# Layer norm, attention and mixture of experts in one pass: a reordered beginning, ScalarE's silu for seven of 34 expert units, and the five steps without a unit placed later

## The edit

1. The gate of the first seven units (m < 7) is taken by one ACT instruction, `Silu`, and the VectorE pass `gated` is left out for them; the second pass multiplies by 1.0 in place of 0.5. ACT's function for the short instruction that loads a table ahead is Silu in place of Tanh, and an Exp one follows after unit 6.
2. Both transposes of x come before the first projections; the low half of the attention weights is made in three pieces in place of two; the keys' and queries' stacking is spread over steps -2, -1 and 0; the four late projections (the second half's keys and queries) run two in each of steps 0 and 1 through two banks, in place of one in each of steps 0 to 3 through one bank; the two late rotations on POOL go to steps 1 and 2 (from 1 and 3), the roundings to steps 4 and 5 (from 3 and 5), their remainders to steps 4 and 5 (from 4 and 6). Parts of the first routing move by one or two steps.
3. The routing weights are turned at steps 2 and 14 (from 1 and 13), and the weighing starts at step 6 (from 5).
4. The steps without a unit are 24, 26, 28, 30 and 32 in place of 7, 9, 11, 13 and 15. The unit of steps 7 to 24 is thereby up to five units further on.

```diff
--- before.py
+++ after.py
@@ -56,14 +56,15 @@
 
 BACK = 5
 UNITS_AHEAD = 2
-UNIT_SKIPS = (7, 9, 11, 13, 15)
-WEIGH_FROM = 5
+UNIT_SKIPS = (24, 26, 28, 30, 32)
+WEIGH_FROM = 6
+SILUS = 7
 SPLIT_LEAD = 2
 EARLY_SPLITS = 2
 WARM_FIRST, WARM_VAR, WARM_SHIFT = 8, 3, 2
 ROUTE_LATE = {"open": 5, "eight": 6, "groups": 8, "four": 9, "chosen": 10, "share": 11}
-TURN_WEIGHTS = 1, 13
-LATE_ROUND, LATE_REST = (3, 5), (4, 6)
+TURN_WEIGHTS = 2, 14
+LATE_ROUND, LATE_REST = (4, 5), (4, 5)
 ROUTING = 19
 WIDE_SLOTS = 3
 CHAIN = 11
@@ -116,6 +117,8 @@
         while down_step.count(d) >= 2:
             d += 1
         down_step.append(d)
+    assert unit_step[SILUS - 1] < BACK
+    ungated = lambda m: max(0, m - SILUS)
     for m in range(CHAIN, MU):
         assert down_step[m - CHAIN] < unit_step[m], (m, down_step[m - CHAIN], unit_step[m])
 
@@ -401,7 +404,7 @@
                 for _, n in uses_gated(s):
                     put_max(n)
                 if s == 1:
-                    sp.wait_ge(stack_kept, 2)
+                    sp.wait_ge(stack_kept, 3)
                     sp.dma_start(raw(K4[MROW:P:QUAD, :, T:2 * T]), raw(K4[MROW:P:QUAD, :, 0:T])).then_inc(k_ones, 16)
                 for i in range(NT):
                     if s == TURN_WEIGHTS[i] + 1:
@@ -473,8 +476,8 @@
                     w1, w2 = wa_cols(col * D, D)
                     out = MSB[:, col, :]
                     pe.matmul(out, w1, x1, start=True, stop=False)
-                    if col == 0:
-                        pe.wait_ge(wa2_done, 1)
+                    if col in (0, 2):
+                        pe.wait_ge(wa2_done, 1 + col // 2)
                     pe.matmul(out, w2, x1, start=False, stop=False)
                     if col == 0:
                         pe.wait_ge(x2_done, 1)
@@ -482,29 +485,26 @@
 
             def project_late(col):
 
-                if col == 0:
-                    pe.wait_ge(v_ready, 2 * NT)
-                wait(pe, late_done, col)
+                wait(pe, late_done, col - 1)
                 x1, x2 = x_cols(T, 2 * T)
                 w1, w2 = wa_cols(col * D, D)
-                product(YB[:, :], w1, w2, x1, x2).then_inc(proj_done, 1)
-
-            def stack_up(n):
-
-                if n == 0:
+                product(VB[col % 2][:, :], w1, w2, x1, x2).then_inc(proj_done, 1)
+
+            def stack_up(n, pair):
+
+                if n == 0 and pair == 0:
                     pe.wait_ge(sel_set, 6)
                 pe.wait_ge(qk2_done, n + 1)
-                for pair in range(2):
-                    if n:
-                        pe.wait_ge(stack_kept, pair + 1)
-                    else:
-                        pe.wait_ge(sum_done, pair + 1)
-                    for part, src in ((2 * n, qk1), (2 * n + 1, qk2)):
-                        for g in (2 * pair, 2 * pair + 1):
-                            r = QUAD * g
-                            last = pe.matmul(MSB[:, g, :], sel[r:r + QUAD, part].rearrange("p h t d -> p (h t d)"), src[r:r + QUAD, n, :],
-                                             start=(part % 2 == 0), stop=(part % 2 == 1))
-                    last.then_inc(stack_done, 1)
+                if n:
+                    pe.wait_ge(stack_kept, 2 * pair + 1)
+                else:
+                    pe.wait_ge(sum_done, pair + 1)
+                for part, src in ((2 * n, qk1), (2 * n + 1, qk2)):
+                    for g in (2 * pair, 2 * pair + 1):
+                        r = QUAD * g
+                        last = pe.matmul(MSB[:, g, :], sel[r:r + QUAD, part].rearrange("p h t d -> p (h t d)"), src[r:r + QUAD, n, :],
+                                         start=(part % 2 == 0), stop=(part % 2 == 1))
+                last.then_inc(stack_done, 1)
 
             def turn(use, emit):
 
@@ -512,8 +512,6 @@
                 emit(use[1]).then_inc(misc_done, 1)
 
             def weights(i):
-                if i == 0:
-                    pe.wait_ge(v_ready, 2 * NT)
                 pe.wait_ge(routed, (i + 1) * ROUTING)
                 for a in range(NA):
                     last = pe.transpose(MB[0:E, a * P:(a + 1) * P], wgt[:, i * NA + a, :], ident)
@@ -525,7 +523,7 @@
                     u, hp = divmod(p, 2)
                     b, g = divmod(u, GROUPS)
                     if p in (0, 4):
-                        pe.wait_ge(stack_kept, 3 + p // 4)
+                        pe.wait_ge(stack_kept, 2 + p // 2)
                     if p == PSTEPS // 2:
                         for n in range(2):
                             pe.wait_ge(stack_in[n], 16 * GH * PARTS)
@@ -568,6 +566,8 @@
                 return last
 
             def turn_max(u):
+                if u == 0:
+                    pe.wait_ge(late_done, 4)
                 pe.wait_ge(mx_used, 2 * (u + 1))
                 return pe.transpose(MB[:, 0:P], MX[:, u % 2, :], ident)
 
@@ -604,7 +604,9 @@
                 product(out[:, :], wm[:, kind, 0, e], wm[:, kind, 1, e], x1, x2).then_inc(done, 1)
 
             def gate(m):
-                wait(pe, a_done, m)
+                if m:
+                    pe.wait_ge(t_done, min(m, SILUS))
+                wait(pe, a_done, ungated(m))
                 first(m, 0, GB, g_done)
 
             def up(m):
@@ -617,7 +619,6 @@
                 i, e = ORDER[m]
                 if m == 0:
                     pe.wait_ge(wd_in, 16)
-                    pe.wait_ge(late_done, 4)
                 if m == LAST_OF[0] + 1:
                     pe.wait_ge(y_done, 1)
                 if e == 0:
@@ -634,11 +635,11 @@
             warm(WARM_SHIFT)
             pe.wait_ge(id_in, 16)
             turn_x(0)
+            turn_x(1)
             pe.wait_ge(wa1_done, 1)
             project(0)
-            turn_x(1)
             project(1)
-            pe.wait_ge(wa2_done, 2)
+            pe.wait_ge(wa2_done, 3)
             values_in(0)
             for s in STEPS:
                 m = unit_at.get(s)
@@ -652,21 +653,28 @@
                     attention(p, k)
                 for use in uses_scored(s):
                     turn(use, values)
+                if s == -2:
+                    stack_up(0, 0)
+                    stack_up(0, 1)
+                if s == -1:
+                    stack_up(1, 0)
                 if m is not None:
                     up(m)
-                if s < 0:
-                    stack_up(s + 2)
                 if s == -1:
                     values_in(1)
-                if 0 <= s < 4:
-                    project_late(s)
+                if s == 0:
+                    stack_up(1, 1)
+                    pe.wait_ge(v_ready, 2 * NT)
+                if s in (0, 1):
+                    project_late(2 * s)
+                    project_late(2 * s + 1)
                 for use in uses_upped(s):
                     turn(use, turn_out)
                 for m in downs_at(s):
                     down(m)
                 for use in uses_last(s):
                     turn(use, TURNS[use[0]])
-            pe.wait_ge(a_done, MU)
+            pe.wait_ge(a_done, ungated(MU))
             turn_y(NT - 1, GB).then_inc(y_turned, 1)
 
         @block.scalar
@@ -696,16 +704,16 @@
             def keep_late(col):
 
                 act.wait_ge(proj_done, 4 + col + 1)
-                act.activation(late[:, col, :], YB[:, :], ACT.Identity, bias=bias[:, col:col + 1]).then_inc(late_done, 1)
-
-            def keep_stack(n):
-
-                for g in range(0, GROUPS, 2):
-                    act.wait_ge(stack_done, 2 * n + g // 2 + 1)
-                    if n:
-                        act.activation(Q4[:, g:g + 2, 0:T], MSB[:, g:g + 2, :], ACT.Copy).then_inc(stack_kept, 1)
-                    else:
-                        act.activation(K4[:, g:g + 2, 0:T], MSB[:, g:g + 2, :], ACT.Identity, bias=tab[:, C_ONE:C_ONE + 1]).then_inc(stack_kept, 1)
+                act.activation(late[:, col, :], VB[col % 2][:, :], ACT.Identity, bias=bias[:, col:col + 1]).then_inc(late_done, 1)
+
+            def keep_stack(n, pair):
+
+                g = 2 * pair
+                act.wait_ge(stack_done, 2 * n + pair + 1)
+                if n:
+                    act.activation(Q4[:, g:g + 2, 0:T], MSB[:, g:g + 2, :], ACT.Copy).then_inc(stack_kept, 1)
+                else:
+                    act.activation(K4[:, g:g + 2, 0:T], MSB[:, g:g + 2, :], ACT.Identity, bias=tab[:, C_ONE:C_ONE + 1]).then_inc(stack_kept, 1)
 
             def read(use, out, src, func=ACT.Copy, **kw):
                 act.wait_ge(misc_done, misc[use] + 1)
@@ -746,7 +754,10 @@
                 wait(act, d_done, m - CHAIN + 1)
                 if m < 2:
                     act.wait_ge(xt_done, NT)
-                act.activation(chain[:, m % CHAIN, :], GB[:, :], ACT.Tanh, scale=0.5).then_inc(t_done, 1)
+                if m < SILUS:
+                    act.activation(chain[:, m % CHAIN, :], GB[:, :], ACT.Silu).then_inc(t_done, 1)
+                else:
```

(56 more changed lines are left out.)

## What the kernel has to compute

```python
xn = layernorm(x)                                  # x: (32, 256, 128)
q, k, v = xn @ Wq.T + bq, xn @ Wk.T + bk, xn @ Wv.T + bv      # 16 heads of 8
attn = softmax(rope(q) @ rope(k).T / sqrt(8)) @ v @ Wo.T + bo
scores = sigmoid(xn @ router_w.T)                  # 32 experts
# 4 groups of 8: the two best groups, in them the best 4 of scores + router_bias
w = 2.5 * scores[best4] / scores[best4].sum()
mixed  = sum over best4 of w * ((silu(xn @ gate_w.T) * (xn @ up_w.T)) @ down_w.T)   # inner 64
shared = (silu(xn @ sg.T) * (xn @ su.T)) @ sd.T    # inner 128
y = x + attn + mixed + shared
```

## Baseline

| | |
|---|---|
| median of 3 runs | 185.56 us (184.19 to 187.22) |
| the profiled execution's own time | 182.83 us |
| its span, slowest core | 181.3 us (other cores from 172.9) |
| PE busy | 155.9 us, 86% |
| DVE busy | 115.1 us, 63% |
| ACT busy | 84.6 us, 47% |
| POOL busy | 71.1 us, 39% |
| mean granted clock, slowest core | 0.959 |

### Its profile

How to read it: one execution, slowest core, us unless ns; L and a number is a source line. 1 busy time by engine, 2 the same in 40 slices (tenths; PEclk the granted TensorE clock), 3 DMA queues, 4 the chain that set the end, 5 groups by cost and what they waited for, 6 DMA issues and landing times.

```text
span 181.3 us, 3543 instructions; the slowest of 8 cores (172.9 to 181.3 us)
## 1 busy us (share of the span) xinstructions
PE 155.9 (86%) x970; PEld 91.4 (50%) x970; DVE 115.1 (63%) x261; ACT 84.6 (47%) x154; POOL 71.1 (39%) x80
## 2 busy tenths in 40 slices
PE   6687859689689994298789999999999999999982
PEld 5475637455364452144535656555555565555531
DVE  0555988697896588047456876696776679435412
ACT  3042967446551633035756644654344553446320
POOL 2221541455999910542144522522325232352200
PEclk9969999999969999759999999999999999999998
DMA  3899000003965699845203140430404244000001
GB/s 119 200 356 324 34 10 3 0 0 75 216 175 151 97 106 149 222 111 168 66 17 84 38 117 6 114 107 14 116 9 112 64 114 117 5 0 0 2 4 58
DMA packets 9223, 16.67 MB, mean 92 GB/s; under 512 B 1444, under 2 KB 2340, under 8 KB 9076
## 3 DMA queue, kind: packets, MB, share of 16 engines
q1 hardware_dynamic: 8772, 15.88, 35.9%
q10 hardware_dynamic: 432, 0.56, 1.2%
HBM read 14.63 MB, written 1.70 MB: 90 GB/s over the span
## 4 chain that ended last, share of the span: by engine, by line
PE 61%; DMA 10%; issue 7%; DVE 6%; SPq 5%; POOL 4%; ACT 4%; DVEq 0%; POOLq 0%; ACTq 0%
PE YB L627 12%; PE MB L566 8%; DMA WB<-wide 7%; PE UB L437 6%; PE MSB L546 5%; PE GB L437 4%; PE GB L438 3%; PE GB L439 3%; PE UB L438 3%; PE UB L439 3%; DMA x_all<-x 3%; PE MB L433 2%; SPq L353 2%; PE MB L576 2%; PE MB L572 2%
## 5 line engine op out<-in xcount | busy, mean ns | idle before, releaser
L846 POOL TENSOR_TENSOR chain<-chain,WB 128x512 f32<-128x512 f32 x32 | 40.7, 1279 | 57.3 <-DVE chain L1022 47.0
L987 DVE TENSOR_REDUCE MX<-MSB 128x4 f32<-128x1024 f32 x32 | 39.0, 1220 | 6.9 <-PE MSB L546 6.9
L1016 DVE SCALAR_TENSOR_TENSOR chain<-chain,GB 128x512 f32<-128x512 f32 x34 | 23.3, 686 | 31.3 <-ACT chain L749 31.3
L736 ACT ACTIVATE PT<-MSB 128x1024 f32<-128x1024 f32 x32 | 32.6, 1020 | 20.3 <-PE MSB L551 15.6
L627 PE MATMUL YB<-chain,wd 128*128 128x512 f32 x68 | 35.4, 613 | 5.6 <-POOL chain L846 5.6
L749 ACT ACTIVATE chain<-GB 128x512 f32<-128x512 f32 x34 | 20.3, 598 | 40.2 <-PE GB L439 39.9
L437 PE MATMUL GB<-xs,wm 128*128 128x512 f32 x34 | 21.6, 636 | 4.6 <-DVE chain L1016 3.3
L1022 DVE SCALAR_TENSOR_TENSOR chain<-chain,UB 128x512 f32<-128x512 f32 x34 | 23.2, 683 | 2.1 <-PE UB L439 1.9
L546 PE MATMUL MSB<-K,Q 24*128 24x256 f32 x128 | 16.7, 337 | 1.3 <-DVE MX L987 0.8
L566 PE MATMUL MB<-PT,V 128*9 128x256 f32 x256 | 17.7, 395 | 0.0
L437 PE MATMUL UB<-xs,wm 128*128 128x512 f32 x34 | 17.1, 502 | 0.1
(11 more groups left out here) (136 smaller groups left out, 205.3 us busy)
## 6 DMA issues: line engine op xcount, KB each, us to landing
WB<-wide SPq DMA_DIRECT2D x32, 256.0 KB, 4.2
stage<-moe_w SPq DMA_DIRECT2D x2, 768.0 KB, 12.5
wd<-moe_w SPq DMA_DIRECT2D x1, 1088.0 KB, 13.0
spill<-qk SPq DMA_DIRECT2D x4, 256.0 KB, 6.7
K<-spill SPq DMA_DIRECT2D x12, 64.0 KB
Q<-spill SPq DMA_DIRECT2D x12, 64.0 KB
WB<-moe_w SPq DMA_DIRECT2D x1, 640.0 KB, 9.5
Q<-NM SPq DMA_DIRECT2D x32, 2.0 KB
```

The lines of the kernel that those rows point to most:

```text
L736: act.activation(PT[:, u % 2, hp, :], MSB[:, 2:4, :].rearrange("p e c -> p (e c)"), ACT.Exp, scale=1.0 / float(np.sqrt(np.float32(HD)))).t ...
L846: pool.tensor_tensor(chain[:, m % CHAIN, :], chain[:, m % CHAIN, :], WB[:, wide_slot(m), routed_rank[m] % 2, :], ALU.mult).then_inc(c_done, 1)
L987: v.tensor_reduce(place, MSB[:, 0:2, :].rearrange("p e (q c) -> p e q c", q=QB), AX.X, ALU.max).then_inc(mx_used, 1)
L1016: v.scalar_tensor_tensor(ch, ch, 1.0, GB[:, :], ALU.add, ALU.mult).then_inc(a_done, 1)
```

## Timing with the edit

Change in run time: +2.5%.

The changed kernel took 189.37 us (median of 10 runs, 186.70 to 197.57) against 184.36 us for the kernel before (10 runs, 182.21 to 187.22): ratio 1.0253, interval [1.0168, 1.0339]. It is slower, by about 5 us. The profiled execution took 187.28 us, with a span of 185.7 us on the slowest core, 179.0 to 185.7 over the cores, and a median core of 183.1 us; the median core of the kernel's other executions was at 180.4 to 186.7. In some executions of every kernel here the cores of one die show a lower granted clock and end later, and the profiled one is of these; the ratios leave such executions out, the medians and ranges do not.

The account below looks back on a forecast made before the run. TensorE was taken to bound the kernel from about 90 us to the end; -3.5 us at the beginning, +1.5 for a second wait and about -1 for the spill gave 185.56 - 3 = 182.5 us, range 177.5 to 188.

Parts of the forecast that it names:

- The beginning, 3.5 us to gain: Before about 90 us, chiefly 20 to 35 us: less TensorE idle time through silu and earlier projections, about -3.5 us.
- The waits of a gate product for VectorE's pass: In the beginning: the next gate product no longer waits for that pass; 3.3 us of waits, 2.5 credited.
- One more table load: On ScalarE: silu adds one table load of 1.3 us, assuming that silu shares a table with tanh.
- the earlier late projections: In the beginning: together with spread stacking they take perhaps 1 us more of the other idle time.
- The transfers, 5.6 us that stay and 1.5 more: TensorE's wait for a WB piece behind the reload of the keys stays at 5.6 us; a second wait adds 1.5.
- The order on the queue: The first refill is issued at step 7 behind the reload of the keys, before at step 6 ahead of it.
- The last microsecond of the sum: A shorter chain from the late keys to their spill: about 1 us less.
- The strongest way to the other side: WB pieces and second spill queue in steps 9 to 13, waits become some 13 us: 190 us; slower by over 2%, 0.15.
- the counter-argument: The strongest opposing case: late pieces in steps 9 to 13 lengthen waits, the clock falls with them, 190 us.
- The steps without a unit, about 0: Moving five of them to 24 to 32 moves TensorE work forward, not away; their idle time moves too: about 0.

## Afterwards

### Why the prediction was wrong

The prediction was 182.5 us, faster by 3; the kernel took 189.37 us, slower by a ratio of 1.0253, outside the range that ended at 188.

**The main cause** of the slowdown is two waits of TensorE for routing weights that the reordering itself made or lengthened, with TensorE's clock at half behind the first on all eight cores and behind the second on six. One is at step 2: the first half's weights are normalised on VectorE after that step's maxima and unit product, though they were ready 3.4 us earlier, and TensorE waits 3.1 us, where it had waited 0.9 to 1.6; steps 2 to 5 went from 9.2 to 14.0 us on the median core. The other is at step 17: with a unit in each of steps 7 to 16 the second half's first unit comes at step 15 and not 20, its weights are turned one step later than before, and TensorE waits 2.9 us for them to land; step 17 to 18 went from 3.6 to 8.6 us. Together that is 9.8 us on the median core. With both waits taken out (the normalisation at the head of step 2, the second weights turned at step 13) and all else of the change left, the median core of the profiled execution went from 183.1 to 175.1 us and the kernel took 179.83 us, 0.968 of the kernel before [0.954, 0.983]: the rest of the change is a gain of about 3%, and the waits turned it into a loss of 2.5%. About half of the first wait's 4.8 us was not won back by this: steps 2 to 5 still took 11.8 us, as a gate product then waited for weights that POOL makes behind the two rotations that the change moved (4.4 us of such waits on one core, 1.0 before).

Point by point:

- **The beginning, 3.5 us to gain: right in size.** Step 0 starts at 26.9 us on the median core and not at 30.7. The waits of a gate product for VectorE's pass, of which 2.5 us had been credited, stood at 25, 33 and 47 us (3.3 us in all, slowest core of the kernel before); after the change there is none before step 5, and 1.8 us of them (core 0) come later, where tanh takes over. How the gain divides between this and the reordering was not measured. In 20 to 35 us core 4 has TensorE busy for 13.70 of 15 us after and 11.13 before. One more table load appeared, as forecast: silu's at 12 to 16 us in place of tanh's, and exp's new at 44 to 50 us, 1283 ns each. All 7 silu instructions come before that second load and all 27 of tanh behind it, so whether silu and tanh share a table, as was assumed, was not shown. The Trainium skill, in "ScalarE: Activation LUTs", section "What ACT_TABLE_LOAD costs", has about 1283 ns for the load, and the trace agrees to the nanosecond.
- **The step that failed: what the reordering moves behind what.** The sum credited the earlier late projections (the second half's keys and queries) and forgot what gave way to them. The normalisation of the first weights went from step 0 to step 2 of VectorE's program and their transpose from step 1 to step 2 of TensorE's, with nothing left in that step to cover it. No term stood for it, and it cost 4.8 us by step 5. Nor did the sum have a term for the turn of the second weights at step 14, which cost 5.0 us at step 17.
- **The transfers, 5.6 us that stay and 1.5 more: wrong in place and in kind.** The wait at 70 us, for routing weights fetched behind the reload of the keys, went: step 10 to 11 took 2.8 us and not 6.9. The order on the queue was as forecast, but the fetch took 6.9 us to land (core 0) and not 13.05. That the wait went is not owed to the steps without a unit, as with these put back step 10 to 11 took 2.2 us; why the fetch was quicker stays open. The last microsecond of the sum, for an earlier spill, was not measured by itself: the spill of the keys was issued at 48.5 us and not at 51.8 (core 0). The wait that came was not in steps 9 to 13 behind the reload of the keys, but at step 17, on the path transpose, write, fetch: write and fetch were issued 6.2 us apart, a step of the queue's program and not a matter of its bandwidth (the DMA share was 0.36 in 95 to 120 us). The strongest way to the other side had queued pieces in steps 9 to 13, too, and its 190 us came near the time for another reason, by luck.
- **The clock: only in the counter-argument.** A wait was priced by its length. Core 0 was busy for all of 40 to 50 us behind the 3.1 us wait, at clock 0.50, which is up to 5 us lost on top of the wait. Within a gate or up product, matmuls of 512 columns started 0.43 us apart in that stretch and elsewhere 0.23. The Trainium skill, in "TensorE: Matmul & The Clock Gate", section "Wait — 56ns, not 53.3ns?", gives 426.7 ns and 215.7 ns for the two levels of 1.2 and 2.4 GHz; the trace agrees with the first and is a little above the second.
- **The steps without a unit, about 0: right.** The kernel before with only these moved took 184.93 us beside 185.74, and with the two waits out the kernels with and without the move took 0.968 and 0.963 of the kernel before, with intervals that overlap. What they do is bring the need for the second half's weights five steps forward, and that is why a turn at step 14 was too late.

One thing stays open, the slowest core. Taking out one wait alone made the median core faster but not the kernel: with the first one out it was 180.2 us and the kernel 189.66, with the second one out 177.0 and 190.31, beside 185.74 us for the kernel before, as in every such execution one core or more was at 185 us or over. In the two that were profiled that core was at half clock from 23 to 44 us and from 25 to 38 us, which began before its step 0 and so before either wait. Such a stretch of 14 to 20 us is not owed to the two waits: it begins at 21 to 23 us on three cores of the kernel before with only the steps without a unit moved, and on two cores with both waits out and these steps put back, where three of six executions still took 185 us. With both waits out and the steps where the change had them the slowest core was at 177 to 182 us in four executions, on another chip, and none of the profiled one had a stretch of over 7 us before step 0. On the median core of all executions the kernel with both waits out was at 175.3 us beside 176.9 for the kernel before, so that most of its gain of 3% in time lies in its slowest cores. Why a core falls to half clock so early and stays there although it is busy, and whether it is by chance that those four executions had fewer such cores, was not settled.

### What to carry to other kernels

When work is reordered in a kernel whose engines walk a common list of steps, look in the new order for each value that crosses engines: where it is made, what stands ahead of it on that engine in the same step, and what the consumer still has to do before it needs it. Moving units earlier also moves the deadline of everything they read, down to a transfer chain of transpose, write and fetch that had been far off the path. Price a wait of TensorE of some 3 us with the half clock behind it, which lasted some 3 to 14 us here and can cost up to half of its own length on top of the wait, and read the slowest core beside the median one: one alone can hide a repair.

### What was not expected of the hardware

The same wait of 3.1 us cost the cores differently: on core 0 the clock was at 0.50 from 37.0 to 50.7 us, fully busy for the last 10 of them, and on core 4 from 39.8 to 43.2 us only. Two cores in the eight profiled executions ran at half clock for about 20 us with TensorE busy for all of it or nearly so, in the beginning of the kernel, and ended 8 us behind the median core of their execution; the five cores with some 14 us of it, beginning ahead of step 0, ended from 1 us ahead of that median to 12 us behind it. VectorE's normalisation of a 128x128 tile took 1.05 to 1.06 us on the eight cores of the changed kernel, where it began within a POOL instruction of 512 columns and ended some 0.15 us after it, and 0.29 us in the kernel before, where POOL was idle. It was not POOL alone: with the normalisation moved to the head of step 2 it took 0.29 us on two cores although POOL was busy all or nearly all the while.
